# A four-stage graph network: GpSimd asks for the attention ring's first eight batches only after the last look-up product

**Trace summary.** The page is one execution under the profiler, slowest core; times in us unless marked ns, Lnnn a source line. Parts: engine busy times, 40 slices in busy tenths (PEclk is TensorE's granted clock), DMA queues, the critical chain, the costliest instruction groups (busy, mean ns, idle before and its releaser), DMA issues. The chain is left out here.

```text
span 2358.9 us, 43198 instructions
## 1 busy us (share of the span) xinstructions
PE 1810.3 (77%) x12912; PEld 1395.7 (59%) x12912; DVE 1608.8 (68%) x5111; ACT 790.2 (33%) x1956; POOL 1334.2 (57%) x1320
## 2 busy tenths in 40 slices
PE   5998988999619999936499996448999818954972
PEld 4787877888504555525377775446777605642642
DVE  6888888888579889744687774568777563345327
ACT  2665655666144444311033331203333130012003
POOL 1777777777136666314577770476777137606721
PEclk8999999999759999965599998559999958976986
DMA  6877777777025646316421110462111025505620
GB/s 191 254 238 232 224 229 234 240 229 219 23 72 165 208 149 204 113 49 228 125 63 43 42 48 3 146 206 54 43 41 46 14 72 203 210 7 193 217 80 27
DMA packets 164974, 317.63 MB, mean 135 GB/s; under 512 B 33383, under 2 KB 103277, under 8 KB 161460
## 3 DMA queue, kind: packets, MB, share of 16 engines
q1 hardware_dynamic: 115534, 213.20, 27.1%
q0 software_dynamic: 44672, 98.77, 15.0%
q10 hardware_dynamic: 4534, 2.85, 0.4%
HBM read 258.89 MB, written 55.81 MB: 133 GB/s over the span
## 5 line engine op out<-in xcount | busy, mean ns | idle before, releaser
L1083 POOL DMA_INDIRECT gated_rows<-p_tab,src_idx x416 | 416.6, 1001 | 172.3 <-issue 162.9
L1434 POOL DMA_INDIRECT ring<-table,src_idx x384 | 377.1, 982 | 148.6 <-issue 113.4
L1978 PE MATMUL bank<-mean_counts,mean_xs 128*128 128x400 bf16 x1800 | 339.6, 335 | 92.3 <-DVE mean_xs L2102 92.3
L1892 POOL DMA_INDIRECT mean_rows<-table,src_idx x288 | 282.9, 982 | 117.4 <-issue 114.0
L1978 PEld LDWEIGHTS bank<-mean_counts,mean_xs 128*128 128x128 bf16 x1800 | 177.6, 100 | 229.7 <-issue 98.1
L1571 PE MATMUL bank<-attention_wide,attention_lo 128*128 128x300 f32 x896 | 298.6, 428 | 16.7 <-DVE attention_wide L1637 12.8
L1552 ACT COPY attention_counts<-bank 128x300 f32<-128x300 f32 x448 | 182.9, 408 | 371.5 <-PE bank L1571 365.2
L1580 PE MATMUL bank<-attention_counts,h_sb 128*128 128x336 f32 (+1 forms) x900 | 284.9, 415 | 1.3 <-DVE acc L1651 1.3
L1632 DVE TENSOR_SCALAR attention_lo<-lo_iota,scratch,w_c 128x128 f32<-128x128 bf16 x448 | 162.2, 362 | 110.8 <-PE bank L1571 106.4
L1112 PE MATMUL bank<-gated_wide_q,gated_comb 128*128 128x256 f32 x832 | 220.3, 388 | 1.1 <-DMA gated_wide_q<-q_tab 1.1
L1571 PEld LDWEIGHTS bank<-attention_wide,attention_lo 128*128 128x128 f32 x896 | 162.1, 193 | 77.5 <-DVE attention_lo L1632 21.6
(11 more groups left out here) (389 smaller groups left out, 3574.0 us busy)
## 6 DMA issues: line engine op xcount, KB each, us to landing
mean_counts<-count_tabs SPq DMA_DIRECT2D x16, 2500.0 KB
attend_hot_lo<-low_hots SPq DMA_DIRECT2D x52, 512.0 KB
scratch<-in_edge_attr_dram SPq DMA_DIRECT2D x51, 512.0 KB, 3.8
count_tabs<-mean_counts SPq DMA_DIRECT2D x8, 2500.0 KB
gated_relr<-rel_rows SPq DMA_DIRECT2D x104, 128.0 KB
gated_ids<-id_rows SPq DMA_DIRECT2D x26, 512.0 KB
gated_wide_q<-q_tab SPq DMA_DIRECT2D x208, 64.0 KB
low_hots<-gated_low_hot SPq DMA_DIRECT2D x26, 512.0 KB
```

The lines of the kernel that those rows point to most:

```text
L1083: pool.indirect_dma_start(out=rows[:, q % TICKS, c, :], out_offset=None, in_=p_tab, in_offset=bass.IndirectOffsetOnAxis(ap=src_idx[:, b, j ...
L1434: pool.indirect_dma_start(out=rows[:, n % RING, j, :], out_offset=None, in_=table, in_offset=bass.IndirectOffsetOnAxis(ap=src_idx[:, gathe ...
L1892: pool.indirect_dma_start(out=rows[:, n % RB, j, :], out_offset=None, in_=table, in_offset=bass.IndirectOffsetOnAxis(ap=src_idx[:, gathere ...
L1978: mm = pe.matmul(BANKS_D[s % 2][:, 0:GW * WD], xs[:, m // 3, m % 3, :], counts[:, s % 2, m // 3, :], start=(m == 0), stop=(m == 3 * NT - 1 ...
```

**Timings so far.**

| | before |
|---|---|
| time, median of 3 | 2359.78 us (2354.03 to 2359.82) |
| profiled execution, its own time | 2360.74 us |
| span of the profile | 2358.9 us |
| TensorE, weight loads | 77%, 59% busy |
| VectorE, ScalarE | 68%, 33% |
| GpSimd | 57% |
| ring gathers (L1434) | 384, mean 982 ns, 377.1 us |
| ring gather, issue to landing | 2.5 us, median |

**Computes.**

```python
def _gat_layer(x, src, dst, edge_attr, W, att_s, att_d, We, att_e, b):
    ...
    h = x @ W
    a_s = h @ att_s
    a_d = h @ att_d
    a_e = ea @ We @ att_e
    alpha = jax.nn.leaky_relu(a_s[src] + a_d[dst] + a_e, NEG_SLOPE)
    m = jax.ops.segment_max(alpha, dst, num_segments=n)
    ex = jnp.exp(alpha - m[dst])
    w = ex / jax.ops.segment_sum(ex, dst, num_segments=n)[dst]
    return jax.ops.segment_sum(w[:, None] * h[src], dst, num_segments=n) + b
```

**Modification.** One wait is put ahead of the first gathers in the logits stage. `looked` is raised by TensorE once for each of the 26 groups (`NGR`), at the last product of the group. The gathers themselves, their order and their ring slots are the same.

```diff
@@ -2289,6 +2289,7 @@
                         pool.indirect_dma_start(out=first_ad,
                                                 out_offset=bass.IndirectOffsetOnAxis(ap=seg_start[:, n:n + 1], axis=0),
                                                 in_=a_d[:, n:n + 1], in_offset=None).then_inc(scattered, 16)
+                    pool.wait_ge(looked, NGR)
                     for n in range(RING):
                         gather_rows(pool, table, rows, rows_in, n)
```

**After the run.** Run time went up by 2.0%.

The changed kernel took 2405.4 us (2398.4 to 2407.3) against 2356.5 us (2351.1 to 2359.8) of the kernel before on the same chips: 48.8 us more, ratio 1.0204 (95% interval 1.019 to 1.0218). The profiled execution had a span of 2404.6 us, against 2358.9 us. The busy sums hardly moved: TensorE 1810.1 us after 1810.3, VectorE 1606.8 after 1608.8, GpSimd 1333.8 after 1334.2. No work was added; it is idle time that grew.

What follows compares the result with a forecast made beforehand. The look-up stretch was taken as bound by loads, DMA engines 89% busy at 256 GB/s. A gain of 4.5 us in each layer, 9 us in all, off 2359.8 gave 2351 us, range 2342 to 2362.

Steps and rivals of the forecast that it cites:

- The step that failed: Start of the pass: first batch needed 28 us after the last look-up, its gathers take 8, so TensorE should not wait.
- GpSimd's end of the stage: 32 gathers, 41.8 us long, start at the last look-up product and end near 1188.6 us.
- The lead of the ring: Gathers in the pass: GpSimd falls back 11.7 us against its consumer; the tightest batch keeps about 2 us of lead.
- The gain: Look-ups of each logits stage: about 23 gathers leave the loads' way and scattered logits load back sooner, 4.5 us a layer.
- The way to the other side: Scatters keep look-ups as long, GpSimd runs out of lead, 3 us a layer: 2366 us; slower by over 0.3% had 0.12.

**Why the prediction was wrong.**

It said 2351 us, 9 less, and 2342 to 2362; the time was 2405.4 us, 48.8 more than before.

The main cause is that the logits stage and the pass behind it, which sums the rows, are separate blocks, and no engine starts the pass before GpSimd has left the stage. GpSimd's 32 gathers, the first eight batches of the ring, take 41 us. Before, they began right behind its scatters and ended, with 5.0 us for leaving, 0.7 us before the pass started in layer 1. Asked for only after the last look-up product, they start 26.5 us later within the stage (25.4 in layer 2) and hold VectorE at the seam for 25.9 us in each layer. The stages grew by 24.75 and 23.4 us, 48.1 of the 48.8. With only the last four of the eight batches behind the wait GpSimd was held for 6.0 and 8.6 us, VectorE for 5.9 us in both layers, and the kernel took 2368.0 us, 11.1 more. With the eight batches asked for inside the pass VectorE passed the seam in 0.32 us, though the rows were asked for later still.

**The step that failed: "The first batch is needed 28 us after the last look-up and takes 8", so that "TensorE should not wait".** It followed the rows from GpSimd to their product, compared them with a pass that starts on time, and found them early enough. They were: no product of the ring waited for rows after the change. But the start of the pass was itself no fixed point. GpSimd's end of the stage, which I had put at 1188.6 us, stood in the sum beside a pass that was to start at 1166; the two cannot both be. The block's end was in the code, and the seam was in the rows as VectorE's first operation of the pass. That the row named TensorE's queue and 0.32 us made it look like nothing: the engine that nearly set it, GpSimd, had 0.7 us of slack.

**The lead of the ring: GpSimd falls back 11.7 us against its consumer and keeps about 2 us of lead.** Wrong for the same reason. Consumer and gathers were held up together; from the last gather of the tightest batch to its product it is 14.9 us, as before. That the lead is a real limit was seen only with the first fill at the head of the pass: there TensorE did wait for rows, and the kernel took 2382.5 us, 25.6 more than before.

**The gain: 4.5 us in each layer from gathers taken out of the loads' way.** The first half of this step was right, the second failed. The gathers did slow the loads: from the first look-up product to the point where VectorE is ready for the scan of the scattered logits, it took 47.1 and 47.2 us before and 41.2 and 43.0 after. But the prediction also needed the scattered logits to arrive earlier, with their load back taking 4 or 5 us in place of 9.8. In layer 1 that load took 7.8 us, and was asked for 9.6 us after the last scatter in place of 8.8. In layer 2 it took 8.1 us as before, asked for after 9.2 us in place of 7.8. So VectorE waited 8.0 and 5.1 us for the scattered logits, where it had waited 1.8 us and not at all. The stretch from first to last look-up product went from 58.7 to 57.0 us and from 59.3 to 56.7, a gain of 1.7 and 2.6 us in place of 4.5. With the scatters and the wait for them left out as well it took 51.8 and 53.1 us, though VectorE was ready for that scan after 41.8 and 41.3 us, much as with them. So the 5.2 and 3.6 us that this took off are mostly the wait for the scatters' result and not slower loads. (The sum had a slip too: 1.5 MB at 332 GB/s are 4.5 us and not 4.4.) The Trainium skill, in "DMA: Bandwidth & Descriptors", section "Specifications", puts the least transfer for full rate at 512 B, with read-modify-write below it. The scatters write 4 B each, but no run here shows how much of their late landing comes from that.

**The way to the other side, priced at 2366 us,** had the look-ups stay as long and GpSimd run out of lead at 3 us a layer. The look-ups did stay nearly as long, but for the scatters' late result and not for slower loads. It named the right engine and the wrong mechanism, and so an eighth of the 24 us lost per layer.

**What to carry to other kernels.**

Before an engine's work is postponed inside a block, find the block's end and ask which engine leaves it last: an engine with 57% busy time may have less than 1 us of slack there, and beyond that slack all work put behind a late event counts in full. Work that runs ahead for the next stage belongs where its engine would otherwise be idle, even if it shares the loads' bandwidth: here it cost about 2 us of a stretch and saved 24. A faster load-bound stretch gains only up to the next thing that its consumer waits for: here the scattered logits took back most of some 6 and 4 us. Where a row names a wait at the start of a block, look at every engine's last instruction before it and not only at the one named.

**What the runs showed that I had not expected.**

- GpSimd leaves a block well after its last gather is shown to have ended: 5.01 us in both layers after the change, 5.01 and 5.00 with half of the ring behind the wait, and 5.00 in layer 1 with the wait ahead of the last two batches. In each of these it had issued 57 indirect DMAs in the block (25 scatters, 32 gathers). Without the scatters, with 32, it was 3.20 us (3.17 in layer 2): last gather, then VectorE's first operation of the pass:

```profile
1175.92 0.94 POOL L1434 DMA_INDIRECT ring<-table,src_idx  x1 [0.30 <-issue]
...
1180.06 0.20 DVE L501 COPY iota<-iota 128x64 f32<-128x64 f32 x1 [24.07 <-PEq L2276]
```

  So the exit seems to grow with the number of indirect DMAs of the block; two counts are too few for a rule, and kind and number were changed together. The landing of the last gather may account for part of it, which is not shown: from issue to landing it is 2.5 us, 1.5 us beyond the 0.96 us that the row shows. The Trainium skill, in "Perfetto Trace Analysis", section "DMA Instruction — SWDGE (GPSIMD)", says that the profiler's end of such a DMA is the end of descriptor generation and not of the transfer; the 2.5 us to landing agree.
- The 25 scatters of 128 elements had landed, by ScalarE's load behind them, only 9.6 us after the issue of the last (1118.2 to 1127.8 us), with no gather behind them, and 8.8 us with the gathers (1118.5 to 1127.2). In layer 2 it was 9.2 and 7.8 us. The gathers did not delay them.
